# The queries' inverse roots as one GpSimd power per pair of token tiles in a cross-attention and expert kernel

## The chip, the cores and the metric

The kernel runs on one core of a Trainium2 chip. The metric is the device time of one execution in microseconds (us), median over runs. A core has TensorE (matmuls and transposes), VectorE, ScalarE, GpSimd and SyncE (which issues DMAs); each runs its own instruction queue in order, and they meet at semaphores. In the profile they are PE, DVE, ACT, POOL and SP.

## What is computed

```python
def _layernorm(x, w, b):                      # per head, over 16 elements; EPS = 1e-6
    mu = jnp.mean(x, axis=-1, keepdims=True)
    var = jnp.var(x, axis=-1, keepdims=True)
    return (x - mu) * jax.lax.rsqrt(var + EPS) * w + b

q = (x @ q_w.T + q_b).reshape(b, s1, H, hd).transpose(0, 2, 1, 3)   # 2 x 1024 tokens, 16 heads of 16
k, v = ...                                                          # 77 keys per batch
q = _layernorm(q, qn_w, qn_b); k = _layernorm(k, kn_w, kn_b)
q = _apply_rope(q) * scale
attn = softmax(q k^T); o = attn v; x = x + (o @ out_w.T + out_b)
x = x + top2_of_8_experts(_layernorm(x))      # each expert 256 -> 1024 -> 256, gelu
```

x is first normalised over its 256 columns. All arithmetic of the matmuls is float32.

## The kernel before

The 2048 tokens are 16 tiles of 128, worked on in 8 pairs (numbered f for the front part, t or r for later parts). A pair goes through: moments and normalised rows (`moments_x`, `rows`), projection to queries, head norm and rope, scores and softmax against 77 keys, value products, output projection and residual, a second norm (`moments_x1`, `rows2`) and the routing (`route`). Then 39 blocks of 128 routed tokens go through the expert weights; that part is no concern of the change.

The attention stage is a software pipeline. Each engine has a function `step(i)`, called for i = -2 to 7 (GpSimd: -3 to 6), in which the order of its work is written out by hand; a step holds the front part of pair i+2, the scores of pairs i and i+1, the output of pair i and the routing of pair i-2. There is no scheduler: what stands earlier in a queue is done earlier.

The head norm of the queries, on VectorE unless said: `query_bias` (L843) takes the projection out of PSUM; ScalarE squares it (L460); `squares_sum` (L862) sums over each head into `qrs` (128 partitions x 32: two tiles of 16 heads); `query_variance` (L866) turns that into variance plus epsilon; `newton(f, 0)` to `newton(f, 10)` find 1/sqrt of it in the tile `root`: a shift and a subtraction on the bits (L883, L885), then three rounds of three operations (L887, L889, L891). `rotated` (L857), `straight` (L872) and `both_parts` (L876) do the rope beside it, and `query_of` multiplies by the root (L896) and adds the rope's bias (L899). The weights are centred beforehand, so no mean is taken off. `cf.sync()` makes VectorE wait until its own counted operations of the front part have finished.

`newton` steps 0 to 7 stand in step i (for f = i+2) behind the variance, spread between other work; steps 8 to 10 stand at the head of the next step, ahead of `residual` and `query_of`. For f=0 they are interleaved with the same root steps of the keys (`key_part`). The routing's last part writes `slots` (L1079) shortly ahead of `query_variance`.

GpSimd already takes the roots of the layer norms' variances as a power of -0.5, for a pair's two columns (128x2) at a time, by `power_of` (L328, `root_of_x` and `root_of_x1`). Its step is `root_of_x(i+3)`, `bias_rows(i+2)` (L334, adds a bias row to xall), `root_of_x1(i-1)`, then `scatter(i-2, 0)` and `scatter(i-2, 1)`, each two indirect DMAs (L343) that write the slot table and wait for `slots`. So scatters stand in GpSimd's steps from i=2 on, the steps whose front pair is f=4 and later. The DMAs' descriptors are written by GpSimd itself.

Of the kernel before, what the change touches and what calls it, by code (L numbers as in the profile page):

```python
# [7 lines left out]
I32 = mybir.dt.int32  # L8
ALU = mybir.AluOpType
# [3 lines left out]
P = 128  # L13
BATCH, SEQ, D = 2, 1024, 256
KEYS = 77
HEADS, HD = 16, 16
# [18 lines left out]
LN_EPS, HEAD_EPS = 1e-5, 1e-6  # L35
# [25 lines left out]
def xattn_moe_kernel(nc, x, ctx_in, wqT, q_b, wkvT, kv_b, qn_w, qn_b, kn_w, kn_b, woT, out_b,  # L61
# [8 lines left out]
    with ExitStack() as ctx:  # L70
        def sb(name, shape, dt=F32):
            return ctx.enter_context(nc.sbuf_tensor(name, shape, dt))

        def sem(name):
            return ctx.enter_context(nc.semaphore(name))
# [42 lines left out]
        xn, xnTs = sb("xn", [P, 2, D]), sb("xnTs", [P, 2, KD, P])  # L118
        qc, qs, qr = sb("qc", [P, 2, D]), sb("qs", [P, 2, D]), sb("qr", [P, 2, D])
        qrs = sb("qrs", [P, 2 * HEADS])  # L120
        root = sb("root", [P, 2, 2 * HEADS])
        qTs = sb("qTs", [P, KD, 2 * P])
        low = sb("low", [P, 2, HEADS])
        probs = sb("probs", [P, 2, KD, PACKED])
# [29 lines left out]
        yb, ys = sb("yb", [P, D]), sb("ys", [P, D])  # L154

        names = """const_in rope_in wq_in wkv_in wo_in hw_in ctx_in x_first x_rest b1_in w2_in b2_in paced
            power_ready vzero_ready xvar_ready xrs_ready x1var_ready x1rs_ready xb_ready rope_steps rope_ready prep
            cT_done cTs_ready kv_done kc_ready ksq_done ks_ready kT_done kz_ready vaug_ready
            front_steps output_steps tail_steps route_steps xn_ready xT_done xnTs_ready q_done qc_ready
            qsq_done qr_ready qT_done qTs_ready pT_done pTs_ready  # L160
# [5 lines left out]
        s = {n: sem(n) for n in names}  # L166
# [30 lines left out]
        def at(work, p, *part):  # L197
            if 0 <= p < PAIRS:
                work(p, *part)
# [124 lines left out]
        def _(pool):  # L324
            def power_of(which, n, buf):

                pool.wait_ge(s[which + "var_ready"], n + 1)
                nc.gpsimd.tensor_tensor(buf, buf, power[0:buf.shape[0], :].to_broadcast(buf.shape), ALU.pow  # L328
                                        ).then_inc(s[which + "rs_ready"], 1)
# [17 lines left out]
            def root_of_x(f):  # L347
                power_of("x", f, bst[:, :, 1, 2])

            def root_of_x1(t):  # L350
                power_of("x1", t, bst2[:, :, 1, 2])

            def step(i):
                if i > -3:
                    at(root_of_x, i + 3)
                at(bias_rows, i + 2)
                at(root_of_x1, i - 1)
                at(scatter, i - 2, 0)
                at(scatter, i - 2, 1)

            nc.gpsimd.memset(power[:], -0.5).then_inc(s["power_ready"], 1)
            for b in range(BATCH):
# [25 lines left out]
            for i in range(-3, PAIRS - 1):  # L388
                step(i)
# [30 lines left out]
            rows_there(0)  # L420
            gather(0, 0)
            root_of_x1(PAIRS - 2)
            gather(1, 1)
            gather(2, 2)
            for j in range(2):
                scatter(PAIRS - 3, j)
            next_gather(3, 0)
            root_of_x1(PAIRS - 1)
            next_gather(4, 1)
            for n in range(UNROLLED):  # L430
# [8 lines left out]
            with pool.Fori(UNROLLED // W1_RING, BLOCKS // W1_RING - 2) as m:  # L439
                for place in range(W1_RING):  # L440
                    n = W1_RING * m + place
# [364 lines left out]
        def _(dve):  # L806
            v = nc.vector
            prep = Steps(dve, s["meta_steps"])
            cf, co = Steps(dve, s["front_steps"]), Steps(dve, s["output_steps"])
# [37 lines left out]
            def of_tiles(table, f):  # L847
                return table[:, 2 * f:2 * f + 2, :].unsqueeze(2).to_broadcast([P, 2, HEADS, HD])
# [14 lines left out]

            def query_variance(f):
                cf.sync()
                cf(v.tensor_scalar(qrs[:], qrs[:], 1.0 / HD, HEAD_EPS, ALU.mult, ALU.add))  # L866

            def straight(f):
                dve.wait_ge(s["qsq_done"], f + 1)
# [5 lines left out]
                cf.sync()  # L875
                cf(v.tensor_tensor(qr[:], qr[:], qc[:], ALU.add))  # L876

            def newton(f, n):

                y, h = root[:, 0, :], root[:, 1, :]  # L880
                cf.sync()
                if n == 0:
                    cf(v.tensor_scalar(h.bitcast(I32), qrs[:].bitcast(I32), 1, None, ALU.arith_shift_right))  # L883
                elif n == 1:
                    cf(v.tensor_scalar(y.bitcast(I32), h.bitcast(I32), -1.0, float(0x5F3759DF), ALU.mult, ALU.add))  # L885
                elif n % 3 == 2:
                    cf(v.tensor_tensor(h, y, y, ALU.mult))  # L887
                elif n % 3 == 0:
                    cf(v.scalar_tensor_tensor(out=h, in0=h, scalar=-0.5, in1=qrs[:], op0=ALU.mult, op1=ALU.mult))  # L889
                else:  # L890
                    cf(v.scalar_tensor_tensor(out=y, in0=h, scalar=1.5, in1=y, op0=ALU.add, op1=ALU.mult))  # L891

            def query_of(f):
                cf.sync()
                q3 = qr[:].rearrange("p a (h d) -> p (a h) d", d=HD)
                cf(v.tensor_tensor(q3, q3, root[:, 0, :].unsqueeze(2).to_broadcast(q3.shape), ALU.mult))  # L896
                cf.sync()
                q4 = qr[:].rearrange("p a (h d) -> p a h d", d=HD)
                v.tensor_tensor(q4, q4, of_tiles(ropeb, f), ALU.add).then_inc(s["qr_ready"], 1)  # L899
# [180 lines left out]

            def step(i):
                at(both_parts, i + 1)
                at(newton, i + 1, 8)
                at(lowest, i, 1, 0)
                at(newton, i + 1, 9)
                at(newton, i + 1, 10)
                at(residual, i - 1)
                at(query_of, i + 1)
                if i == -1:
                    keys_in()  # L1090
                if i > -2:
                    at(rows, i + 2)
                at(moments_x1, i - 1)
                at(lowest, i, 1, 2)
                at(route, i - 2, 0)
                at(route, i - 2, 1)
                at(route, i - 2, 2)
                at(route, i - 2, 3)
                at(route, i - 2, 4)
                at(route, i - 2, 5)  # L1100
                at(moments_x, i + 3)
                at(route, i - 2, 6)
                at(route, i - 2, 9)
                at(route, i - 2, 7)
                at(route, i - 2, 10)
                at(route, i - 2, 8)
                at(output, i, 0)
                if i == ROUTED[0] + 2:
                    block_list(0)
                at(route, i - 2, 11)  # L1110
                at(lowest, i + 1, 0, 1)
                at(query_bias, i + 2)
                at(route, i - 2, 12)
                at(route, i - 2, 13)
                at(route, i - 2, 14)
                at(route, i - 2, 15)
                at(rotated, i + 2)
                at(squares_sum, i + 2)
                at(route, i - 2, 16)
                at(lowest, i + 1, 0, 0)  # L1120
                at(query_variance, i + 2)
                if i == -2:
                    key_part(0)
                at(newton, i + 2, 0)
                if i == -2:
                    key_part(1)
                at(newton, i + 2, 1)
                if i == -2:
                    key_part(2)
                at(newton, i + 2, 2)  # L1130
                if i == -2:
                    key_part(3)
                at(output, i, 1)
                at(newton, i + 2, 3)
                if i == -2:
                    key_part(4)
                at(lowest, i + 1, 0, 2)
                at(newton, i + 2, 4)
                if i == -2:
                    key_part(5)  # L1140
                at(straight, i + 2)
                at(newton, i + 2, 5)
                if i == -2:
                    key_part(6)
                at(rows2, i - 1)
                at(newton, i + 2, 6)
                if i == -2:
                    key_part(7)
                at(lowest, i + 1, 1, 1)
                at(newton, i + 2, 7)  # L1150
                if i == -2:
                    for n in range(8, 12):
                        key_part(n)
# [39 lines left out]
            y, h = kroot[:, 0, :], kroot[:, 1, :]  # L1193
# [26 lines left out]
            def keys_in():  # L1220
                dve.wait_ge(s["kT_done"], 1)
                for b in range(BATCH):
                    for c in range(KD):
                        at = (KD * b + c) * KEYS
                        wide = [P, HPC, KEYS]
                        v.tensor_tensor(kz[b][:, HPC * c:HPC * (c + 1), :],
                                        kT_bank[:, at:at + KEYS].unsqueeze(1).to_broadcast(wide),
                                        masks[:].unsqueeze(2).to_broadcast(wide), ALU.mult
                                        ).then_inc(s["kz_ready"], 1)

            dve.wait_ge(s["rope_ready"], 2)
            for i in range(-2, PAIRS):
                step(i)
# [111 lines left out]
```

## Time and profile before

| | us |
|---|---|
| median of 3 runs | 503.59 (503.15 to 506.26) |
| the profiled execution | 503.4 |
| its span, first to last instruction | 501.4 |
| TensorE busy | 440.1 (88%) |
| VectorE busy | 221.8 (44%) |
| ScalarE busy | 200.9 (40%) |
| GpSimd busy | 168.1 (34%) |

The span holds a start of about 36 us (keys, tables, first pairs), the attention steps up to about 165 us and the expert blocks up to the end. The busy shares are means over these stages: VectorE's 44% is nearly full use in the attention stage and a tenth to a third behind it. The granted clock is given as a share of 2.4 GHz, so that 0.50 is 1.2 GHz; its mean over the run is 0.96. TensorE's ends are modelled, so a busy TensorE is not one at its peak.

### The profile page before, as it was taken

The page shows a single profiled execution, that of the slowest core. Times are in us where ns is not written, and L with a number is a line of the kernel's source. Part 1 is how long each engine was busy: PE and PEld are TensorE (multiplying, and loading weights), DVE is VectorE, ACT ScalarE, POOL GpSimd, SP SyncE. Part 2 cuts the span into 40 slices and gives each one's busy share as a digit, 9 for nine tenths or more (in the row PEclk, how much of TensorE's full clock was granted, in tenths as well). Part 3 has the DMA queues.
Part 4 walks back from the last instruction along what each step waited for, and adds up shares of the span by engine and source line. Part 5 has one row for each costly group of instructions (what it writes and reads, how often), then busy time and mean ns, then how long its engine had stood idle before and what let it go on. Part 6 is the DMA issues. An engine that isn't in the chain of part 4 may idle for free.

```text
span 501.4 us, 10353 instructions
## 1 busy us (share of the span) xinstructions
PE 440.1 (88%) x2929; PEld 395.6 (79%) x2930; DVE 221.8 (44%) x827; ACT 200.9 (40%) x691; POOL 168.1 (34%) x187
## 2 busy tenths in 40 slices
PE   3437999999999969689899999999999999999970
PEld 1225888788787858689799999999999999999960
DVE  4988789999999732353311212121211111121210
ACT  1106777767766715334132233223323332332210
POOL 2410120522432451454543343334333433432121
PEclk9859999999999989979999999999999999999995
DMA  6707992123110544457766756675676657686115
GB/s 166 185 9 110 350 404 78 29 16 42 31 16 23 94 149 136 119 149 182 142 199 200 205 155 175 199 193 143 190 205 158 177 189 207 148 261 189 22 21 178
DMA packets 58078, 73.31 MB, mean 146 GB/s; under 512 B 25350, under 2 KB 46240, under 8 KB 57856
## 3 DMA queue, kind: packets, MB, share of 16 engines
q1 hardware_dynamic: 49536, 62.69, 41.9%
q0 software_dynamic: 8512, 10.26, 12.2%
q8 instruction: 14, 0.23, 0.2%
q14 instruction: 16, 0.13, 0.1%
HBM read 63.16 MB, written 12.90 MB: 152 GB/s over the span
## 4 chain that ended last, share of the span: by engine, by line
PE 52%; DVE 24%; DMA 14%; issue 4%; SPq 3%; POOL 1%; POOLq 0%; DVEq 0%; ACT 0%; another core or an unknown queue 0%
PE bank L738 23%; PE bank L752 21%; DMA table<-slot_table 8%; DVE low L944 3%; DMA acc_rows<-ys,sidx 2%; DMA w1b<-in 2%; DVE xn L838 2%; PE bank L620 1%; PE bank L606 1%; PE bank L686 1%; PE bank L572 1%; DVE bst L827 1%; DVE qc L872 1%; DVE qr L876 1%; DMA slot_table<-entry,slots 1%
## 5 line engine op out<-in xcount | busy, mean ns | idle before, releaser
L532 ACT ACTIVATE hTs<-bank,b1s 128x128 f32<-128x128 f32 x312 | 88.5, 369 | 174.5 <-PE bank L738 174.4
L738 PEld LDWEIGHTS bank<-xgTs,w1b 128*128 128x128 f32 x1248 | 148.2, 196 | 8.6 <-issue 4.1
L738 PE MATMUL bank<-xgTs,w1b 128*128 128x128 f32 x1248 | 149.3, 279 | 5.6 <-DVE xgTs L1238 2.7
L752 PE MATMUL bank<-w2s,hTs 128*128 x624 | 141.2, 379 | 0.7 <-DVE yb L1246 0.7
L752 PEld LDWEIGHTS bank<-w2s,hTs 128*128 128x128 f32 x624 | 115.5, 190 | 15.2 <-issue 1.1
L404 POOL DMA_INDIRECT acc_rows<-ys,sidx x39 | 62.0, 1590 | 130.6 <-DVE gs L1254 120.7
L1246 DVE TENSOR_TENSOR yb<-bank,b2s 128x256 f32<-128x256 f32 x39 | 16.5, 424 | 121.1 <-PE bank L752 121.1
L477 ACT ACTIVATE probs<-bank,low 128x77 f32<-128x77 f32 x256 | 59.7, 348 | 3.5 <-DVE low L944 3.1
L1238 DVE COPY xgTs<-bank 128x256 f32<-128x256 f32 x39 | 16.5, 424 | 88.3 <-PE bank L686 88.1
L397 POOL DMA_INDIRECT xg<-xn_rows,gidx x39 | 39.3, 1007 | 31.9 <-POOL gidx L394 31.9
L582 PE MATMUL bank<-kz,qTs 128*128 128x308 f32 (+2 forms) x128 | 41.4, 435 | 2.2 <-ACT probs L477 2.2
L606 PE MATMUL bank<-vpack,pTs 128*128 128x136 f32 (+1 forms) x320 | 42.1, 281 | 0.9 <-ACT pTs L486 0.8
L343 POOL DMA_INDIRECT slot_table<-entry,slots x32 | 32.0, 1000 | 31.8 <-DVE slots L1079 20.7
L606 PEld LDWEIGHTS bank<-vpack,pTs 128*128 128x128 f32 (+1 forms) x320 | 39.6, 190 | 2.7 <-ACT pTs L486 1.5
L328 POOL TENSOR_TENSOR bst<-bst,power 128x2 f32<-128x2 f32 x16 | 11.3, 707 | 87.9 <-DVE bst L832 84.2
L944 DVE TENSOR_REDUCE low<-bank 128x6 f32<-128x462 f32 (+1 forms) x48 | 27.7, 577 | 4.0 <-PE bank L582 4.0
L486 ACT COPY pTs<-bank 128x384 f32<-128x384 f32 x64 | 24.5, 446 | 3.6 <-PE bank L594 3.5
L582 PEld LDWEIGHTS bank<-kz,qTs 128*128 128x128 f32 x128 | 19.9, 194 | 4.6 <-ACT probs L477 3.2
L594 PE MATMUL bank<-ident,probs 128*128 128x128 f32 (+1 forms) x160 | 22.8, 273 | 0.4 <-issue 0.4
L594 PEld LDWEIGHTS bank<-ident,probs 128*128 128x128 f32 (+1 forms) x160 | 18.2, 139 | 4.0 <-issue 4.0
L614 PE MATMUL bank<-ident,xn 128*128 128x128 f32 x64 | 10.8, 295 | 11.3 <-DVE pos L1059 6.2
L394 POOL COPY gidx<-table 128x1 int32 (+1 forms) x39 | 9.0, 230 | 31.8 <-PE bank L686 14.2
(137 smaller groups left out, 377.7 us busy)
## 6 DMA issues: line engine op xcount, KB each, us to landing
w1b<-in SPq DMA_DIRECT2D x39, 1024.0 KB
w2s<-in SPq DMA_DIRECT2D x8, 1024.0 KB, 11.9
acc_rows<-xall SPq DMA_DIRECT2D x8, 256.0 KB, 5.1
xn_rows<-xn SPq DMA_DIRECT2D x8, 256.0 KB, 8.3
xall<-in SPq DMA_DIRECT2D x1, 1536.0 KB, 8.2
b2s<-in SPq DMA_DIRECT2D x1, 1024.0 KB, 11.5
table<-slot_table SPq DMA_DIRECT2D x39, 1.0 KB
xg<-xn_rows,gidx POOLq DMA_INDIRECT x39
```

The source lines that it names most:

```text
L343: nc.gpsimd.indirect_dma_start(slot_table, bass.IndirectOffsetOnAxis(ap=slots[:, r % 2, j, k:k + 1], axis=0), entry[:, r % 2, j, k, :], No ...
L397: nc.gpsimd.indirect_dma_start(xg[:, place, :], None, xn2_rows, bass.IndirectOffsetOnAxis(ap=gidx[:, place:place + 1], axis=0)).then_inc(g ...
L404: nc.gpsimd.indirect_dma_start(acc_rows, bass.IndirectOffsetOnAxis(ap=sidx[:, 0:1], axis=0), ys[:], None, compute_op=ALU.add).then_inc(s[" ...
L477: last = nc.scalar.activation(probs[:, j, h // HPC, h % HPC * KEYS:(h % HPC + 1) * KEYS], score_banks[third][:, (h - lo) * KEYS:(h - lo + ...
L486: nc.scalar.copy(pTs[:, c, first:last, :].rearrange("p n q -> p (n q)"), turn_banks[part][:, 0:(last - first) * P]).then_inc(s["pTs_ready" ...
L532: last = nc.scalar.activation(hTs[:, place, j, :], hT_banks[a][:, (j % 4) * P:(j % 4 + 1) * P], ACT.Gelu, bias=b1s[:, bass.ds(KF * e + j, 1)])
L582: last = mm(score_banks[third][:, at:at + (hi - lo) * KEYS], qTs[:, lo // HPC, j * P:(j + 1) * P], kz[p // PAIRS_B][:, lo:hi, :].rearrange ...
L594: done = nc.tensor.transpose(turn_banks[part][0:hi - lo, (n - first) * P:(n - first + 1) * P], probs[:, j, c, lo:hi], ident[:])
L606: last = mm(o_bank[:, group * c:group * (c + 1)], pTs[0:hi - lo, c, n, :], vpack[b][0:hi - lo, c, n, :], start=n == 0, stop=n == len(PACKS ...
L738: last = mm(hT_banks[j // 4][:, (j % 4) * P:(j % 4 + 1) * P], w1b[:, place, k, j * P:(j + 1) * P], xgTs[:, k, :], start=k == 0, stop=k == ...
L752: last = mm(y_bank[:, 0:D], hTs[:, place, j, :], w2s[:, bass.ds(KF * e + j, 1), :].rearrange("p a d -> p (a d)"), start=j == 0, stop=j == ...
L944: v.tensor_reduce(low[:, j, lo:hi], score_banks[third][:, 0:(hi - lo) * KEYS].rearrange("p (h n) -> p h n", n=KEYS), AX.X, ALU.min).then_i ...
```

## The change

The eleven root steps, their function and the tile `root` are taken out. `query_variance` signals a new semaphore, GpSimd raises `qrs` to the power -0.5 in place (128x32, one instruction per pair, last in its step), and `query_of` waits for that and multiplies by `qrs`. The keys keep their root steps on VectorE.

```diff
-        root = sb("root", [P, 2, 2 * HEADS])
...
+            def root_of_q(f):
+                power_of("q", f, qrs[:])
+
...
@@ GpSimd's step(i)
                 at(root_of_x1, i - 1)
                 at(scatter, i - 2, 0)
                 at(scatter, i - 2, 1)
+                at(root_of_q, i + 2)
...
             def query_variance(f):
                 cf.sync()
-                cf(v.tensor_scalar(qrs[:], qrs[:], 1.0 / HD, HEAD_EPS, ALU.mult, ALU.add))
+                v.tensor_scalar(qrs[:], qrs[:], 1.0 / HD, HEAD_EPS, ALU.mult, ALU.add).then_inc(s["qvar_ready"], 1)
...
-            def newton(f, n):
...
             def query_of(f):
                 cf.sync()
+                dve.wait_ge(s["qrs_ready"], f + 1)
                 q3 = qr[:].rearrange("p a (h d) -> p (a h) d", d=HD)
-                cf(v.tensor_tensor(q3, q3, root[:, 0, :].unsqueeze(2).to_broadcast(q3.shape), ALU.mult))
+                cf(v.tensor_tensor(q3, q3, qrs[:].unsqueeze(2).to_broadcast(q3.shape), ALU.mult))
...
@@ VectorE's step(i)
                 at(both_parts, i + 1)
-                at(newton, i + 1, 8)
                 at(lowest, i, 1, 0)
-                at(newton, i + 1, 9)
-                at(newton, i + 1, 10)
                 at(residual, i - 1)
                 at(query_of, i + 1)
...
                 at(query_variance, i + 2)
-                at(newton, i + 2, 0)
...
                 at(lowest, i + 1, 1, 1)
-                at(newton, i + 2, 7)
```

`power_of`, which the new function calls, is as before:

```python
def power_of(which, n, buf):
    pool.wait_ge(s[which + "var_ready"], n + 1)
    nc.gpsimd.tensor_tensor(buf, buf, power[0:buf.shape[0], :].to_broadcast(buf.shape), ALU.pow
                            ).then_inc(s[which + "rs_ready"], 1)
```

## Rows read from the trace of the kernel before

**Rows 1.** the page: chain that ended last, by engine; VectorE's key-score minimum

```profile
PE 52%; DVE 24%; DMA 14%; issue 4%; SPq 3%; POOL 1%; POOLq 0%; DVEq 0%; ACT 0%; another core or an unknown queue 0%
...
L944 DVE TENSOR_REDUCE low<-bank 128x6 f32<-128x462 f32 (+1 forms) x48 | 27.7, 577 | 4.0 <-PE bank L582 4.0
```

**Rows 2.** two groups of the root tile: ns min/median/max, first and last start

```profile
L887 DVE TENSOR_TENSOR root<-root x24: 191/191/195, 23.1 to 152.8; 128x32 f32<-128x32 f32 x24
L891 DVE SCALAR_TENSOR_TENSOR root<-root x24: 178/182/193, 24.6 to 153.7; 128x32 f32<-128x32 f32 x24
```

**Rows 3.** window (one of four): length; PE, PEld, DVE, ACT, POOL busy; clock; DMA

```profile
100.00:120.00 20.00, 19.06 (x131) 16.19 (x129) 18.93 (x70) 14.12 (x49) 6.53 (x7) 1.00 0.33 39
```

**Rows 4.** TensorE's timeline: start, length, line, tiles, count [idle before <-releaser]

```profile
49.15 0.66 PE L614 MATMUL bank<-ident,qr 128*128 128x128 f32 x4 [1.06 <-DVE qr L899]
80.59 0.63 PE L614 MATMUL bank<-ident,xn 128*128 128x128 f32 x4 [0.45 <-DVE xall L966]
...
109.80 1.43 PE L606 MATMUL bank<-vpack,pTs 128*128 128x136 f32 x10 [0.30 <-ACT pTs L486]
118.05 0.63 PE L614 MATMUL bank<-ident,xn 128*128 128x128 f32 x4 [0.61 <-issue]
```

**Rows 5.** GpSimd's groups by line and form: count, busy us, mean ns

```profile
L328 POOL TENSOR_TENSOR bst<-bst,power 128x2 f32<-128x2 f32 x16 | 11.3, 707 | 87.9 <-DVE bst L832 84.2 <-DMA blockid<-in 3.5
L334 POOL TENSOR_TENSOR xall<-xall,bo 128x512 f32<-128x512 f32 x8 | 10.1, 1263 | 3.8 <-DVE xn L838 3.8
...
L377 POOL TENSOR_TENSOR ropeb<-sinw,hws 128x256 f32<-128x256 f32 x1 | 0.7, 728 | 3.0 <-DMA sinw<-in 3.0
```

**Rows 6.** GpSimd's timeline, the instructions behind which the new one stands

```profile
23.24 1.26 POOL L334 TENSOR_TENSOR xall<-xall,bo 128x512 f32<-128x512 f32 x1
96.76 1.47 POOL L343 DMA_INDIRECT slot_table<-entry,slots  x1 [0.30 <-issue]
115.28 0.96 POOL L343 DMA_INDIRECT slot_table<-entry,slots  x1 [0.30 <-issue]
```

**Rows 7.** VectorE's timeline: variance (L866) and multiplication by the root (L896)

```profile
30.03 0.69 DVE L896 TENSOR_TENSOR qr<-qr,root 128x512 f32<-128x512 f32 x1
42.38 0.17 DVE L866 TENSOR_SCALAR qrs<-qrs 128x32 f32<-128x32 f32 x1
47.67 0.69 DVE L896 TENSOR_TENSOR qr<-qr,root 128x512 f32<-128x512 f32 x1
57.04 0.17 DVE L866 TENSOR_SCALAR qrs<-qrs 128x32 f32<-128x32 f32 x1
63.77 0.68 DVE L896 TENSOR_TENSOR qr<-qr,root 128x512 f32<-128x512 f32 x1
73.14 0.17 DVE L866 TENSOR_SCALAR qrs<-qrs 128x32 f32<-128x32 f32 x1
80.37 0.68 DVE L896 TENSOR_TENSOR qr<-qr,root 128x512 f32<-128x512 f32 x1
...
99.00 0.68 DVE L896 TENSOR_TENSOR qr<-qr,root 128x512 f32<-128x512 f32 x1
117.86 0.68 DVE L896 TENSOR_TENSOR qr<-qr,root 128x512 f32<-128x512 f32 x1
```

**Rows 8.** VectorE beside GpSimd: timelines at 23, 105 and 106 us

```profile
23.28 1.27 DVE L889 SCALAR_TENSOR_TENSOR root<-root,qrs 128x32 f32<-128x32 f32 x1
...
105.65 0.17 DVE L832 TENSOR_SCALAR bst<-bst 128x2 f32<-128x2 f32 x1
106.03 0.16 DVE L1034 TENSOR_TENSOR cum<-cum,mask 128x8 bf16<-128x8 bf16 x1
...
105.90 0.72 POOL L328 TENSOR_TENSOR bst<-bst,power 128x2 f32<-128x2 f32 x1 [7.68 <-DVE bst L832]
```

**Rows 9.** windows and TensorE's timeline after TensorE had stood still

```profile
186.00:188.00 2.00, 2.00 (x11) 2.00 (x11) 0.00 (x0) 0.27 (x1) 0.99 (x2) 0.50 0.47 156
...
184.49 5.44 PE L738 MATMUL bank<-xgTs,w1b 128*128 128x128 f32 x32 [2.75 <-DVE xgTs L1238]
```

More of the change, by code:

```diff
@@ L156, in xattn_moe_kernel @@
         names = """const_in rope_in wq_in wkv_in wo_in hw_in ctx_in x_first x_rest b1_in w2_in b2_in paced
-            power_ready vzero_ready xvar_ready xrs_ready x1var_ready x1rs_ready xb_ready rope_steps rope_ready prep
+            power_ready vzero_ready xvar_ready xrs_ready x1var_ready x1rs_ready qvar_ready qrs_ready xb_ready rope_steps rope_ready prep
             cT_done cTs_ready kv_done kc_ready ksq_done ks_ready kT_done kz_ready vaug_ready
@@ L876, in both_parts @@
                 cf(v.tensor_tensor(qr[:], qr[:], qc[:], ALU.add))
-            def newton(f, n):
[L880 to L891, printed above, removed]
             def query_of(f):
                 cf.sync()
+                dve.wait_ge(s["qrs_ready"], f + 1)
                 q3 = qr[:].rearrange("p a (h d) -> p (a h) d", d=HD)
-                cf(v.tensor_tensor(q3, q3, root[:, 0, :].unsqueeze(2).to_broadcast(q3.shape), ALU.mult))
+                cf(v.tensor_tensor(q3, q3, qrs[:].unsqueeze(2).to_broadcast(q3.shape), ALU.mult))
                 cf.sync()
@@ L1123, in step @@
                     key_part(0)
-                at(newton, i + 2, 0)
                 if i == -2:
                     key_part(1)
-                at(newton, i + 2, 1)
                 if i == -2:
                     key_part(2)
-                at(newton, i + 2, 2)
                 if i == -2:
@@ L1133, in step @@
                 at(output, i, 1)
-                at(newton, i + 2, 3)
                 if i == -2:
@@ L1137, in step @@
                 at(lowest, i + 1, 0, 2)
-                at(newton, i + 2, 4)
                 if i == -2:
@@ L1141, in step @@
                 at(straight, i + 2)
-                at(newton, i + 2, 5)
                 if i == -2:
@@ L1145, in step @@
                 at(rows2, i - 1)
-                at(newton, i + 2, 6)
                 if i == -2:
```

## The prediction

> **What bounds the kernel now.** I began with the page's chain of the work that ended last, by engine: TensorE holds half of it and VectorE a quarter [rows 1]. By place, VectorE's share lies almost wholly in the attention stage (about 20 to 165 us), TensorE's in the expert blocks behind it. The windows of the attention stage come next: from 80 to 160 us VectorE and TensorE are both busy 19 us of 20 [rows 3]. So two engines are nearly full, and a saving on one is worth only what the other has to spare. TensorE's timeline shows how much that is: in a step of 18.9 us it is idle 0.61 us ahead of the transposes of the next rows and 0.30 us ahead of the value products [rows 4]; without those 0.9 us a step can't get shorter, whatever VectorE saves. In the two steps before the routing starts (49 to 80 us) TensorE's gaps are 1.06 us in front of the turn at 49.15 and 0.45 us at 80.59, with none worth a term between [rows 4]. Last comes GpSimd's timeline, because the new operation joins its queue: GpSimd is busy 6.5 us of 20, yet its work comes in bursts, and one burst (four slot scatters) stands just ahead of the new operation [rows 3, 6].
>
> **What is removed.** Eleven root steps per pair, each 0.18 to 0.19 us [rows 2]: 11 x 0.185 = 2.0 us per pair, 16 us over eight pairs, on an engine that is full. What of it can come back: for f=0 the steps lie among the key steps, and only the last three stand alone, 3 x 0.19 = 0.6 us. For f=1, 1.06 us (TensorE's gap at 49.15). For f=2 nothing and for f=3 0.45 us, since TensorE is dense there. For f=4 to 7 at most 0.9 us each. The most that the removal is worth by itself is 0.6 + 1.06 + 0.45 + 4 x 0.9 = 5.7 us. The tile root is freed too, and that moves nothing.
>
> **What is added: the price of one power.** Before has no power of 128x32; it has 16 of 128x2, at 707 ns mean [rows 5]. GpSimd's two-input multiplication and addition give its line: 128x256 take 728 ns and 128x512 take 1263, so (1263 - 728)/256 = 2.09 ns per element and 728 - 535 = 193 ns per instruction [rows 5]. Of the power's 0.70 us some 0.51 are therefore more than starting an instruction, for two elements. If all of that is per element, one costs 0.25 us and 32 cost 0.19 + 32 x 0.2535 = 8.3 us. If all of it is once per instruction, the price is 0.70 + 30 x 0.0021 = 0.77 us. If half is once, 0.19 + 0.25 + 32 x 0.127 = 4.5 us. I take 8.3: the nearest row is the same operation, its excess over an ordinary one has only the two elements to hang on, and 193 ns for the start of an instruction are already taken out. Both ends stay for the range.
>
> The Trainium skill (GPSIMD Engine Reference, 3.1) puts an elementwise two-input operation on GpSimd at about 2.6 cycles per element, which by its 1.2 GHz would be an estimated 0.26 us for the whole power. The row speaks against it: at two elements the power already takes 0.70 us [rows 5]. By that figure the sum below would come to about 498, by the row to 541.
>
> **What is added: the wait, and what stands ahead of it.** The power of pair f goes to the end of GpSimd's step; VectorE now waits for it in query_of (L896) of the next step. GpSimd takes it up after VectorE's variance (L866) and after all that its queue holds. A semaphore costs 0.1 us each way (L832 ends at 105.82, L328 starts at 105.90) [rows 8]. So the earliest L896 is (start of the power) + 8.3 + 0.1, against its time in before [rows 6, 7]:
> - f=0: bias_rows ends at 23.24 + 1.26 = 24.50; 32.9 against 30.03: +2.9.
> - f=1: the variance ends at 42.55, start 42.65; 51.05 against 47.67: +3.4.
> - f=2: 57.31; 65.7 against 63.77: +1.9.
> - f=3: 73.41; 81.8 against 80.37: +1.4.
> - f=4: the four scatters of the routed pair stand ahead, the last ends at 96.76 + 1.47 = 98.23; 106.6 against 99.00: +7.6.
> - f=5: the last scatter ends at 116.24; 124.6 against 117.86: +6.8. f=6 and f=7 have the same distances (the last scatter ends 1.6 us ahead of L896 in each), +6.8 each.
>
> The removed steps are not taken off again: VectorE only comes to the wait earlier. Queued behind the waiting instruction are all of its step: the query's last addition, the rows and moments of later pairs, the next key-score minimum and the routing. TensorE waits for the turned query, ScalarE for its scores, and GpSimd's next power for the moments. Nothing else can fill it, because the next variance needs that same chain; so each delay goes through one for one. Sum: 2.9 + 3.4 + 1.9 + 1.4 + 7.6 + 3 x 6.8 = 37.6 us.
>
> The sum stands against the profiled execution's own 503.4 us (span 501.4 and 2.0 around it), which is 0.2 under the median of the three runs. 503.4 + 37.6 = 541.0. Everything behind the attention stage follows VectorE's block list and moves along unchanged.
>
> **TensorE's clock.** With VectorE waiting, TensorE stands still for most of 7 us in four steps. After the 2.75 us gap at 184.49 the granted clock was 0.50, its 1.2 GHz level, and 32 matmuls took 5.44 us [rows 9]. TensorE's work from the query's turn to the next projection is some 5 us, with about 1 us to spare before VectorE asks for it; at the low level that spare is used up and 0 to 1.5 us per stalled step are lost. I cost it at nothing in the forecast and at up to 7 us in the range.
>
> **The rivals.**
> - The price is split, near 4.5 us. f=0 -0.6, f=1 -0.4, f=3 -0.45, f=4 +3.8, f=5 to 7 +3.0 each: +11.4, so 514.8. For it: some part of a call is surely fixed. Against: no row shows how large.
> - The price is nearly all per instruction, 0.77 us, and the kernel gets no slower. f=0 to 3 give 2.1 us back; at f=4 the power ends at 99.0, just when L896 started before (+0.1); at f=5 it ends 0.75 us ahead of L896's old time, and so three times: -2.1 + 0.1 - 2.25 = -4.25, so 499.1. The scatters set that floor, not the power. It decides below 2.0 us per power: there -2.1 + (2.0 - 0.7) + 3 x (2.0 - 1.45) is about zero.
> - The power holds up VectorE while it runs. L889, which reads two tiles in SBUF, took 1.27 us instead of 0.18 while GpSimd's bias_rows ran, and ended with it [rows 8]. If the power does that, L872 and L876 and what follows come after it for f=0 to 3 and not beside it: two at 0.7 (the shape of L896) and two minima at 0.58 [rows 1, 7], 2.6 us, four times: 541 + 10 = 551. Against it: at 106.03 an addition with two such inputs took 0.16 us inside the power at 105.90 [rows 8]. The Trainium skill (SBUF — State Buffer, two separate sides) says that the pair of ports is an exclusive lock for a whole instruction; by that rule the addition at 106.03 should have stood until 106.62, and the trace disagrees for the power while it agrees for bias_rows.
>
> **How the numbers follow.** Price near 8.3 (6.5 or more) without the lock 0.50; with it 0.07; split price that costs over 1% (3.1 to 6.5 us per power) 0.18; price of 0.8 to 3.1 us, within 1% either way, 0.19; something that gives over 1% 0.06 (it needs TensorE's gaps to close fully and a power under 0.5 us). 1%, 5 us, is about what a measurement of this kernel tells from no change. So faster 0.06, same 0.19, slower 0.75. The predicted time is the likeliest, 541. The range is wide because the price is unknown by a factor of ten: from 502 (a power of 1.4 us) to 548 (8.3 us with the clock's 7), leaving out some 0.1 at each side. The likeliest case's own range is 528 to 548.
>
> **What would show it.** L328 on the 128x32 form gives the price at once: near 8.3 confirms, under 2.0 overturns it. L896 should show idle time in front, released by L328, about 9 us for f=5 to 7 (6.8 of delay and the 2 us by which VectorE comes earlier) and 3 to 5 for f=1 to 3. The step from 99 to 118 should grow from 18.9 to about 25.7 us. L872 inside a power at 0.69 us refutes the lock. The expert blocks should take what they took. The prediction is wrong if the price per element falls with the number of elements, or if the scatters, with GpSimd to themselves, end sooner than in [rows 6].

## The result and the profile after

The change makes the kernel slower, by half as much as forecast: 524.29 us (median of 4 runs) against 504.92, a ratio of 1.035 with a 95% interval of 1.026 to 1.044. Run again beside other kernels it gave 1.036 (1.031 to 1.042). One of the four runs (528.7) and a few of those below are slow executions, and all ratios are formed without them; by the other three the change costs 17.8 us in the mean. The forecast was 541, with 528 to 548 as the range of the likeliest case; the measured time lies in the wide range, on the forecast side, but the step is 18 to 19 us and not 37.6.

| | before | after |
|---|---|---|
| median | 504.92 | 524.29 |
| profiled execution, its span | 503.4, 501.4 | 525.35, 523.4 |
| TensorE, VectorE busy | 440.1, 221.8 | 449.5, 209.2 |
| GpSimd busy | 168.1 | 212.7 |
| start of the multiplication by the root, pairs 0 to 3 | 30.03, 47.67, 63.77, 80.37 | 30.59, 49.00, 64.86, 80.71 |
| the same, pairs 4 to 7 | 99.00, 117.86, 136.51, 154.37 | 104.22, 127.63, 151.27, 173.39 |
| first start of an expert block's result | 200.9 | 219.6 |

The line numbers are those of the changed kernel from here on: the power is L327, the scatters L342, the variance L869, the multiplication by the root L885. The page's chain that ended last, by engine and the first items by line, and three of its costliest groups:

```profile
PE 55%; DMA 14%; POOL 10%; DVE 7%; SPq 6%; issue 5%; POOLq 0%; DVEq 0%
...
L327 POOL TENSOR_TENSOR qrs<-qrs,power 128x32 f32<-128x32 f32 x8 | 44.0, 5505 | 11.1 <-DVE qrs L869 11.0
L342 POOL DMA_INDIRECT slot_table<-entry,slots x32 | 32.3, 1010 | 33.6 <-DVE slots L1068 22.5
...
L327 POOL TENSOR_TENSOR bst<-bst,power 128x2 f32<-128x2 f32 x16 | 11.3, 709 | 51.9 <-DVE bst L835 48.0
```

Against [rows 1], VectorE's share of the chain fell from 24% to 7% and GpSimd's rose from 1% to 10%. The power of 32 elements takes 5.5 us, not 8.3. The routed steps are no longer full on either big engine; the window that answers to [rows 3]:

```profile
100.00:120.00 20.00, 15.49 (x92) 13.95 (x91) 13.96 (x52) 8.16 (x29) 8.96 (x7) 0.83 0.09 7
```

One such stall, pair 5's, in the changed kernel's second profile (that of its repeat), first GpSimd's timeline:

```profile
117.23 1.03 POOL L342 DMA_INDIRECT slot_table<-entry,slots  x1 [3.51 <-DVE slots L1068]
118.56 0.96 POOL L342 DMA_INDIRECT slot_table<-entry,slots  x1 [0.30 <-issue]
119.83 1.03 POOL L342 DMA_INDIRECT slot_table<-entry,slots  x1 [0.30 <-issue]
121.17 0.96 POOL L342 DMA_INDIRECT slot_table<-entry,slots  x1 [0.30 <-issue]
122.15 5.45 POOL L327 TENSOR_TENSOR qrs<-qrs,power 128x32 f32<-128x32 f32 x1
```

and VectorE's beside it:

```profile
116.23 0.17 DVE L1068 TENSOR_REDUCE slots<-posk 128x4 int32<-128x32 f32 x1
...
116.87 0.17 DVE L869 TENSOR_SCALAR qrs<-qrs 128x32 f32<-128x32 f32 x1
...
122.40 0.69 DVE L955 TENSOR_TENSOR xall<-xall,bank 128x512 f32<-128x512 f32 x1 [0.68 <-PE bank L623]
...
127.70 0.69 DVE L885 TENSOR_TENSOR qr<-qr,qrs 128x512 f32<-128x512 f32 x1 [4.61 <-POOL qrs L327]
```

The variance is there at 117.04, but GpSimd has been taken by the scatters since 117.23 (it began to wait for `slots` before that), and starts the power at 122.15. VectorE has done all that stands ahead of the wait by 123.1 and stands still for 4.6 us. Of the 10.7 us from the variance to L885, 5.45 are the power and 5.1 the queue ahead of it.

### The profile page after: what moved, and what is told of

It is laid out like the page before. It is cut to its first block, busy times and chain, and to the rows that moved or that the text cites. A ratio compares the mean times of both kernels' runs of the same rounds, so it can differ in the third digit from the quotient of the medians.

```text
span 523.4 us, 10281 instructions
## 1 busy us (share of the span) xinstructions
PE 449.5 (86%) x2929; PEld 407.1 (78%) x2930; DVE 209.2 (40%) x739; ACT 200.0 (38%) x691; POOL 212.7 (41%) x195
## 4 chain that ended last, share of the span: by engine, by line
PE 55%; DMA 14%; POOL 10%; DVE 7%; SPq 6%; issue 5%; POOLq 0%; DVEq 0%
PE bank L741 22%; PE bank L755 21%; DMA table<-slot_table 11%; POOL qrs L327 6%; PE bank L609 3%; PE bank L623 3%; POOL slot_table L342 3%; PE bank L585 2%; PE bank L617 2%; DMA w1b<-in 2%; PE bank L689 1%; PE bank L597 1%; SPq L269 1%; DVE qr L885 1%; DMA blockid<-in 1%
## 5 line engine op out<-in xcount | busy, mean ns | idle before, releaser
L741 PEld LDWEIGHTS bank<-xgTs,w1b 128*128 128x128 f32 x1248 | 151.1, 199 | 14.0 <-DMA w1b<-in 8.5
L741 PE MATMUL bank<-xgTs,w1b 128*128 128x128 f32 x1248 | 152.3, 282 | 10.8 <-DMA w1b<-in 7.4
L327 POOL TENSOR_TENSOR qrs<-qrs,power 128x32 f32<-128x32 f32 x8 | 44.0, 5505 | 11.1 <-DVE qrs L869 11.0
L342 POOL DMA_INDIRECT slot_table<-entry,slots x32 | 32.3, 1010 | 33.6 <-DVE slots L1068 22.5
L609 PE MATMUL bank<-vpack,pTs 128*128 128x136 f32 (+1 forms) x320 | 45.3, 296 | 0.2 <-ACT pTs L489 0.2
L585 PE MATMUL bank<-kz,qTs 128*128 128x308 f32 (+2 forms) x128 | 42.7, 448 | 2.1 <-ACT probs L480 2.1
L609 PEld LDWEIGHTS bank<-vpack,pTs 128*128 128x128 f32 (+1 forms) x320 | 43.1, 205 | 1.5 <-issue 0.8
L327 POOL TENSOR_TENSOR bst<-bst,power 128x2 f32<-128x2 f32 x16 | 11.3, 709 | 51.9 <-DVE bst L835 48.0
L597 PE MATMUL bank<-ident,probs 128*128 128x128 f32 (+1 forms) x160 | 24.5, 287 | 0.4 <-issue 0.4
L585 PEld LDWEIGHTS bank<-kz,qTs 128*128 128x128 f32 x128 | 21.2, 206 | 4.5 <-ACT probs L480 3.1
L617 PE MATMUL bank<-ident,qr 128*128 128x128 f32 x32 | 7.1, 360 | 19.3 <-DVE qr L888 19.3
```

What stands on the lines that cost most here:

```text
L342: nc.gpsimd.indirect_dma_start(slot_table, bass.IndirectOffsetOnAxis(ap=slots[:, r % 2, j, k:k + 1], axis=0), entry[:, r % 2, j, k, :], No ...
L585: last = mm(score_banks[third][:, at:at + (hi - lo) * KEYS], qTs[:, lo // HPC, j * P:(j + 1) * P], kz[p // PAIRS_B][:, lo:hi, :].rearrange ...
L597: done = nc.tensor.transpose(turn_banks[part][0:hi - lo, (n - first) * P:(n - first + 1) * P], probs[:, j, c, lo:hi], ident[:])
L609: last = mm(o_bank[:, group * c:group * (c + 1)], pTs[0:hi - lo, c, n, :], vpack[b][0:hi - lo, c, n, :], start=n == 0, stop=n == len(PACKS ...
L741: last = mm(hT_banks[j // 4][:, (j % 4) * P:(j % 4 + 1) * P], w1b[:, place, k, j * P:(j + 1) * P], xgTs[:, k, :], start=k == 0, stop=k == ...
```

## The experiments

Each ran beside the kernel before; ratios are to it. Because single times scatter by a per cent, the start of the multiplication by the root of pair 7 is read as well (154.4 in before, 173.4 in the changed kernel). It scatters too: the run that prices the power below is the kernel before up to its appended operations, and there pair 7 multiplies at 153.54 and the first block's result comes at 200.04, against 154.37 and 200.88. A difference of under 1 us in one profile therefore says little. The power beside, the filler, the repeat of the changed kernel and the kernel with both ways ran on another chip, where before takes 508.81 us and has no profile.

**The price by size.** GpSimd's end of the kernel before, with powers and multiplications appended:

```diff
+            for size in (1, 2, 4, 8, 16, 32, 64, 128):
+                for op in (ALU.pow, ALU.mult):
+                    nc.gpsimd.tensor_tensor(pout[:, at_:at_ + size], pin[:, 0:size],
+                                            power[:].to_broadcast([P, size]), op)
```

> The kernel before, with 18 more operations on GpSimd behind its last work: powers and multiplications of 1, 2, 4, 8, 16, 32, 64 and 128 elements per partition over 128 partitions, a power of 32 elements whose inputs are 1.0 (the others have 1.7), and one of 32 elements over 16 partitions. Theory (a fixed part and a slope): the two points known, 0.70 us at 128x2 and 5.43 us at 128x32, give (5.43 - 0.70)/30 = 0.158 us per element and 0.39 us fixed, so 0.54, 0.70, 1.02, 1.65, 2.9, 5.4, 10.5 and 20.6 us. Rival (the price falls with the number, or goes in blocks of elements): steps in the row, or 128x128 well under 20 us. Multiplications near 0.2 us plus 2.1 ns per element. The inputs of 1.0 tell whether the price hangs on the values (then far from 5.4); 16 partitions tell whether each element is one vector over the partitions (then 5.4 again, not an eighth). The total time says nothing here.

Groups of the appended lines; each x2 group at L456 is one power and one multiplication of the same size, L459 is the power of inputs 1.0, L460 that over 16 partitions:

```profile
L456 POOL TENSOR_TENSOR probs<-probs,power 128x128 f32<-128x128 f32 x2 | 21.1, 10554 | 0.0
L456 POOL TENSOR_TENSOR probs<-probs,power 128x64 f32<-128x64 f32 x2 | 10.8, 5398 | 0.0
L456 POOL TENSOR_TENSOR probs<-probs,power 128x32 f32<-128x32 f32 x2 | 5.6, 2818 | 0.0
L459 POOL TENSOR_TENSOR probs<-probs,power 128x32 f32<-128x32 f32 x1 | 5.4, 5407 | 0.0
L460 POOL TENSOR_TENSOR probs<-probs,power 16x32 f32<-16x32 f32 x1 | 5.4, 5406 | 0.0
L456 POOL TENSOR_TENSOR probs<-probs,power 128x16 f32<-128x16 f32 x2 | 3.1, 1545 | 0.0
...
L456 POOL TENSOR_TENSOR probs<-probs,power 128x8 f32<-128x8 f32 x2 | 1.8, 912 | 0.0
...
L456 POOL TENSOR_TENSOR probs<-probs,power 128x2 f32<-128x2 f32 x2 | 0.9, 440 | 0.0
L456 POOL TENSOR_TENSOR probs<-probs,power 128x1 f32<-128x1 f32 x2 | 0.7, 379 | 0.1
```

A straight line: from 64 to 128 elements the pair of operations grows by 10.3 us, 0.161 per element for both, and the multiplication's part of that is 0.002. Over all sizes a power costs about 0.158 us per element of the free dimension and about 0.39 us once. Inputs of 1.0 for 1.7, and 16 partitions for 128, make no difference. Both ends of the forecast's price were wrong in form: a good half of the two-element row is paid once.

**The power ahead of the scatters.**

```diff
+                at(root_of_q, i + 2)
                 at(scatter, i - 2, 0)
                 at(scatter, i - 2, 1)
-                at(root_of_q, i + 2)
```

> The changed kernel with one thing moved: GpSimd takes the query's power ahead of the four slot scatters of its step, not behind them. Theory (the queue ahead of the power carries most of the loss): for pairs 4 to 7 the power starts about 0.1 us behind the variance and ends at 5.5 us behind it, before VectorE asks for it; the wait at L885 is gone for these, each step falls back to about TensorE's 18 us, and with +0.3 us carried over from the first four pairs the time is 500 to 502 us, under the kernel before. Rival (a long power hurts wherever it stands, by the ports or because the scatters come later and hold up the routing): 510 us or more, or the same stall at another line.

Ratio 1.001 (0.997 to 1.004), median 505.81 against 504.81: the whole loss is gone, so the queue ahead of the power was what made its price felt. VectorE no longer waits for a root from pair 2 on; pair 7 multiplies at 151.22, 3.2 us ahead of before. But the kernel isn't faster: the stall is gone as the theory had it, and of the rival it came true that the scatters come later. The time lies between the two. The chain of work that ended last, behind the attention stage:

```profile
155.11 8.39 DMA slot_table<-entry,slots
163.55 0.04 issue
163.59 0.49 SPq L269
...
164.60 6.11 DMA table<-slot_table
...
171.57 0.39 SPq L266
```

The last scatter of the fourth pair now starts at 155.11, where the changed order has put it behind the power, and its data land 8.4 us later. SyncE can't load the first block's table before 164.60, as late as in before (164.64), and by then the next pair's scatters are under way (from 162.69): this load takes 6.1 us where it took 1.73. That the one makes the other slow is inferred; it fits the last version below, whose load goes out ahead of them and takes 1.75. The first expert weights are asked for at 171.57 against 167.22, and the first block's result comes at 202.0 against 200.9.

**The same wait, a power of two elements.**

```diff
-                power_of("q", f, qrs[:])
+                power_of("q", f, qrs[:, 0:2])
```

> The changed kernel, the power taken of two of the 32 columns only, so the other columns are scaled by the variance and not by its root; semaphores, order and queue as changed. Theory (price times queue): at 0.70 us the power ends at 99.0 for pair 4 and 0.75 us ahead of before's L896 for pairs 5 to 7; -2.1 + 0.1 - 2.25 gives 499 to 500 us. Rival (the wait itself, or the clock, costs): 505 us or more. The routing sees other values, so the expert blocks may differ by some us; the start of L885 of the last pair (before 154.4, theory 150) is the sharper number.

Ratio 0.996 (0.992 to 0.999), pair 7 at 151.27. So semaphores and order alone cost no more than they save; the price does. The gain of 3.1 us is short of the expected 4.4. The first four pairs gave back 3.5 us, more than the 2.1 forecast, and the four routed ones nothing, where 2.15 was expected; why they gave nothing stands in GpSimd's timeline:

```profile
107.90 1.03 POOL L342 DMA_INDIRECT slot_table<-entry,slots  x1 [2.73 <-DVE slots L1068]
109.24 1.34 POOL L342 DMA_INDIRECT slot_table<-entry,slots  x1 [0.30 <-issue]
110.88 1.49 POOL L342 DMA_INDIRECT slot_table<-entry,slots  x1 [0.30 <-issue]
112.67 0.96 POOL L342 DMA_INDIRECT slot_table<-entry,slots  x1 [0.30 <-issue]
113.64 0.73 POOL L327 TENSOR_TENSOR qrs<-qrs,power 128x2 f32<-128x2 f32 x1
```

with VectorE's beside the two long ones:

```profile
109.05 0.68 DVE L875 TENSOR_TENSOR qc<-qc,cosw 128x512 f32<-128x512 f32 x1
...
110.85 0.68 DVE L879 TENSOR_TENSOR qr<-qr,qc 128x512 f32<-128x512 f32 x1
...
114.47 0.69 DVE L885 TENSOR_TENSOR qr<-qr,qrs 128x512 f32<-128x512 f32 x1 [1.04 <-POOL qrs L327]
```

A scatter that begins 0.03 to 0.2 us inside L875 or L879, VectorE operations with two SBUF inputs, takes 1.34 or 1.49 us instead of 0.96 ([rows 6] has one of 1.47 too). This profile is of the longest of the ten executions, but its extra time lies behind the attention stage (308.4 us from the first block's result to the end, 300.5 in before), and the kernel without a root, next, has the same 1.34 and 1.49. With the root steps gone VectorE is earlier against the scatters, two of four fall on L875 and L879, and the burst grows from 4.8 to 5.7 us. The Trainium skill (SBUF — State Buffer, two separate sides) describes, for VectorE operations in a 2-port mode, a GpSimd DMA whose descriptors wait for the port that VectorE holds. L875 and L879 are two-input operations and not shown to run in such a mode, so whether it is the same wait is open; here it is 0.4 to 0.5 us each. Nor does every two-input operation do it: with the power first, the scatters at 115.22 and 151.25 begin 0.02 to 0.03 us inside L885, whose inputs are both in SBUF too, and keep the 1.03 us that a burst's first scatter takes anyway, while L885 takes 0.75 us for 0.69. What separates L885 from the other two is not shown.

**The removal alone.** No root at all, the query is multiplied by its variance.

```diff
-                at(root_of_q, i + 2)
...
-                dve.wait_ge(s["qrs_ready"], f + 1)
+                dve.wait_ge(s["qvar_ready"], f + 1)
```

> The root is left out wholly: no root steps and no power, the query is multiplied by its variance. That is the removal alone. Theory (TensorE bounds the step as soon as VectorE is relieved): at most 5.7 us come back, 498 us, and the steps from pair 4 on take about 18.0 us (18.9 in before) with VectorE idle some 1 us in each. Rival (VectorE is the bound and TensorE's busy time is stretched waiting): 2.0 us per pair come back, 16 us, and the time is near 488 us with steps of 16.8 us.

Ratio 0.992 (0.987 to 0.996), median 499.55 against 504.81; pair 7 at 148.26, 6.1 us earlier (5.3 by before's second profile), and the first block's result at 194.8, also 6.1 earlier. The steps from pair 3 to 6 take 17.66 us (before 18.6 to 18.9). So 2.0 us of VectorE's work per pair are worth 0.7 to 0.8 us each over the eight pairs: TensorE bounds the rest, busy 19.8 us of 20, as the same window as in [rows 3] shows:

```profile
100.00:120.00 20.00, 19.82 (x138) 17.48 (x137) 18.28 (x66) 14.37 (x53) 7.44 (x7) 1.00 0.17 29
```

**A power beside, waited for by nobody.**

```diff
                 at(scatter, i - 2, 1)
+                at(root_beside, i + 2)
```

> The kernel before, root steps and all, with a power of 128x32 on a spare tile of GpSimd's own at the end of each of its steps for which a front pair exists, waited for by nobody but the next such power. Theory (a power is only its 5.4 us on GpSimd and stops nobody else): L872, L876 and L896 keep their 0.68 to 0.69 us, L896 of the last pair stays at 154.4 us within 0.5, the time at that of before. Rival (a running power holds the ports that VectorE's two-input operations need): such operations last until the power ends, some us each, and the last pair comes 5 us late or more.

Ratio 1.004 (1.000 to 1.008), which reaches down to no change; pair 7 at 155.98, so 1.6 us late: neither nothing nor 5 us. VectorE's large two-input operations keep their lengths. Below are this kernel's multiplication by the root (L904; it lies inside a power for pair 0 and pairs 4 to 7), the changed kernel's L875 (inside for pairs 0 to 3), and L875 with the power first, inside for all eight:

```profile
L904 DVE TENSOR_TENSOR qr<-qr,root x8: 677/684/693, 29.7 to 156.0; 128x512 f32<-128x512 f32 x8
```

```profile
L875 DVE TENSOR_TENSOR qc<-qc,cosw x8: 676/682/684, 24.5 to 164.4; 128x512 f32<-128x512 f32 x8
```

```profile
L875 DVE TENSOR_TENSOR qc<-qc,cosw x8: 679/681/682, 24.4 to 146.9; 128x512 f32<-128x512 f32 x8
```

So a running power does not hold up these operations. What it does is delay the next operation in its queue. At 135.58 it takes 5.45 us, `bias_rows` starts at 141.01 (138.65 in before), and falls on the routing's comparisons, which take 1.45 us for two instead of 0.49:

```profile
141.01 1.26 POOL L335 TENSOR_TENSOR xall<-xall,bo 128x512 f32<-128x512 f32 x1
```

```profile
141.18 1.45 DVE L1020 TENSOR_TENSOR ahead_of<-lsub 128x128 f32<-128x128 f32 x2
```

The step to pair 7 is 0.8 us longer than in before. Another 0.8 us lies in the step to pair 5, where TensorE waits 0.9 us for ScalarE's copy at 109.5. Why that copy was late I did not find; none of the added powers runs between 103.54 and 116.85, so they are not shown to be its cause.

**TensorE kept at work in the stall.**

```diff
+                if f >= 4:
+                    pe.wait_ge(s["qc_ready"], f + 1)
+                    for _ in range(36):
+                        nc.tensor.transpose(front_bank[:, 0:P], ident[:], ident[:])
                 pe.wait_ge(s["qr_ready"], f + 1)
```

> The changed kernel, with TensorE kept at work in the stalls of pairs 4 to 7: 36 transposes of the identity into the query's bank (some 3.9 us at full clock), just ahead of its wait for the turned query. Theory (the fall of the clock costs what the queue and the price leave over): the granted clock stays at 1.00 after each stall, the step from pair to pair falls from 23.4 to about 22.8 us, L885 of the last pair comes some 1.5 to 2 us earlier than 173.4. Rival (the clock falls in VectorE's shadow and costs nothing): L885 of the last pair stays at 173.4 within 0.4 us.

> The changed kernel as it is, again, beside the others and on their chip: 519 to 526 us, L885 of the last pair at 173.4 us within 0.4. It is the base for the run with the filler.

The time is the same: 1.037 (1.032 to 1.042) against 1.036 (1.031 to 1.042), pair 7 at 173.27 and 173.53. But the clock did cost something. The windows, first of the changed kernel, then with the filler (length; PE, PEld, DVE, ACT, POOL busy; granted clock; DMA):

```profile
105.00:110.00 5.00, 4.31 (x20) 4.31 (x21) 4.76 (x19) 0.84 (x3) 0.00 (x0) 0.50 0.00 0
110.00:115.00 5.00, 5.00 (x28) 4.12 (x27) 4.04 (x21) 2.55 (x8) 2.60 (x3) 0.86 0.01 3
```

```profile
105.00:110.00 5.00, 5.00 (x35) 4.60 (x35) 4.72 (x21) 2.80 (x9) 0.00 (x0) 1.00 0.00 0
110.00:115.00 5.00, 3.82 (x28) 2.88 (x27) 4.79 (x23) 2.00 (x7) 2.60 (x3) 1.00 0.00 0
```

After the stall TensorE works at its 1.2 GHz level for about 6 us in the one and stays at 2.4 GHz in the other. From pair 4's multiplication to `slots` it is 116.23 - 104.21 = 12.0 us without the filler and 114.72 - 103.51 = 11.2 us with it: the clock's 0.8 us. For pairs 5 and 6 the same distance is 12.2 and 10.7 us without it, 11.2 and 10.4 with it. These gains don't shorten the step because the scatters, now 0.8 us earlier against VectorE, run into L875 and L879 (1.34 and 1.49 us again) and take 5.7 us instead of 4.9. The steps to pair 5 are 23.52 us with the filler and 23.49 without, and from pair 4 to pair 7 it is 69.8 us with and 69.3 without; that pair 7 comes 0.3 us sooner is the filler run's earlier start. So the rival's number came true, but not by its reason: the clock's cost is real, and at this place it is worth nothing to take away.

**Both ways.** Root steps on VectorE for pairs 0, 1 and 7, the power for pairs 2 to 6, ahead of the scatters.

```diff
+POWERED = (2, 3, 4, 5, 6)
...
+                if i + 2 in POWERED:
+                    power_of("q", POWERED.index(i + 2), qrs[:])
                 at(scatter, i - 2, 0)
```

> Both ways: the root steps on VectorE for pairs 0, 1 and 7, GpSimd's power for pairs 2 to 6, ahead of the scatters. Pairs 0 and 1 are those whose power ends behind VectorE's question even with nothing ahead of it; pair 7's power would hold up the scatters of the last pair that the first block list waits for. Theory: nothing is lost at pairs 0, 1 and 7, up to 0.5 us is won at pair 3 and 0.9 us at each of 4 to 6, the routing comes on time, and the time is 2 to 3.5 us under before (ratio 0.993 to 0.996). Rival (what the attention stage wins, the loads of the first expert blocks give back anyway): L896 of the last pair at 151 us but the first result of an expert block (200.8 us in before) no earlier, and a ratio of 1.000.

Ratio 0.997 (0.994 to 0.999), median 507.23 against 508.81: the best of the versions with their work complete, 1.6 us under before, less than the 2 to 3.5 expected and with an interval that only just leaves out no change. Pair 7 multiplies at 151.99, 2.4 us early. In its profile the first table load goes out at 162.25 (before 164.64) and lands as fast as in before, but the load behind the first weights takes 11.04 us where it took 9.00, and the first block's result starts at 201.6, no earlier than in before. That is what the rival said. But two profiles of one and the same changed kernel have that second load at 8.72 and 10.49 us, and their first result at 219.6 and 222.4, so one profile can't tell what the power did there; the runs say that some of the gain stays, and where it does is open.

## Why the prediction was right or wrong

- *Two nearly full engines, and at most 5.7 us to gain from the removal.* Right: 5.3 to 6.1 us at pair 7 with no root at all, 5.3 in the medians.
- *The price of one power, 8.3 us.* Wrong, and this is the step that failed. All of the 0.51 us that the two-element row has over an ordinary operation was put down to the elements. The runs show 0.39 us once and 0.158 per element, 5.45 us for 32: of those 0.51 us some 0.2 are paid once and 0.3 for the two elements. The split case named beside it (half paid once, 4.5 us, 514.8) was nearer, from below; it had a chance of 0.18. With the right price the forecast would have been about 521.
- *The wait and the queue.* Right in place and sign: the four scatters stand ahead, L885 is released by the power, the delay goes through to the expert blocks about one for one (19.0 us at pair 7, 18.7 at the first block's result; 19.2 and 21.5 in the repeat). With 5.45 us (5.98 for the first, as this profile has it; 5.43 in the repeat) the prediction's own formula gives +0.6, +0.5, 0 and -0.45 for pairs 0 to 3, +4.8 for pair 4 and +4.0 for each of 5 to 7: 17.4 us, 520.8. Measured: 519.9 to 525.4 us in three runs, 17.8 us over before in the mean.
- *Stalls of 7 us in four steps, the clock at nothing.* For pairs 4 to 7 VectorE's stalls are 5.8 us once and 4.6 three times, TensorE's gaps in them 4.5 and 3.4. The steps to pairs 5, 6 and 7 are 0.6, 1.0 and 0.3 us longer than the formula has them and the way to pair 4 is 0.2 us shorter, which with the 17.4 makes up the 19.0 at pair 7. With the clock held up by the filler the way to `slots` in these steps is 0.8, 1.0 and 0.2 us shorter, so the clock accounts for the excess. It was in the range, not in the sum.
- *A step of 25.7 us from 99 to 118.* 23.4 to 23.7.
- *The lock.* Refuted as predicted: L875 takes 0.68 us in the four pairs where it lies inside a power, and in all eight with the power first.
- *The rival that the price is per instruction.* Refuted by the sizes. Its other half, that the scatters set the floor, held: with a power of 0.7 us VectorE still waits 1.0 us per routed pair.
- *What would make it wrong: a price per element that falls with the number.* That is what a fixed part looks like from a row of two elements; the mean price per element falls from 0.35 us at two to 0.17 at 32.

Open stays the profile's extra 3.5 us behind the first block's result (L741 waits 15.9 us for weights against 4.7 in before); the repeat waits 6.2 us there, but its first block's result comes 2.7 us later and its span is the same 523.6 us. These 3 us or so lie in the weights and table loads, at another place in each execution, and what causes them was not found.

## What to carry to other kernels

A row of two elements can't tell a fixed cost from a cost per element; if a price is to be scaled sixteenfold, take the middle of both readings and keep the ends, or look for a second size. Before an operation is moved to an idle engine, read that engine's queue at the moment when the operation becomes ready: here its 34% busy share hid a burst of 5 us just there, and moving the new work ahead of the burst gave the whole loss back. Then follow what is now behind it: the scatters, which then end 3.3 us later, held up the first load of the next stage, and no gain was left.

## What the runs showed of the hardware

- A GpSimd power of float32 costs 0.39 us plus 0.158 us per element of the free dimension, the same over 16 as over 128 partitions and for an input of 1.0 as of 1.7. An addition costs 2.1 ns per element [rows 5], so the power is some 75 times as dear.
- A running power does not hold up VectorE's two-input operations (0.68 us in all), while a GpSimd addition of 1.26 us does: two comparisons of 0.49 us took 1.45.
- A power that begins within 0.01 us of L875 (or the same operation at L880) took 5.98 us, in two profiles; where they begin 0.2 us apart it takes 5.42 or 5.43. The cause is not shown.
- A slot scatter that begins 0.03 to 0.2 us inside L875 or L879 takes 1.31 to 1.49 us for 0.96, in every profile where they meet so; one that begins inside L885, also with two SBUF inputs, keeps its length.
